# Fourier mixer on eight cores: order and banks of two layers, twelve loads of x, bias scaling on GpSimd, weight scaling in parts

## The edit

The first layer's matmuls for the 64 outputs now come before those for the 128, and their relus, rests and the DMA that repeats them follow that order; the two banks trade places. The last chunk of the second layer writes banks 0 and 1. Of the next image's stage A, 4 groups (before: 6, one of them ahead of the last second layer) come before stage E. x is loaded and summed in 12 pieces of 8 channels, not 16 of 6. The bias scaling moves from VectorE to GpSimd; there it stands before the first split of x, and for later images after the odd add of group 12. The first two splits of x of an image come one group earlier on GpSimd. The scaling of the weights, one block on VectorE after group 4, is cut into five parts (`bound_weights`, `find_weight_powers`, `scale_weights`, `split_second_weights`, `split_first_weights`, the old operations in nearly the old order) that stand between the copies of stage A. `find_scale` moves behind `rest_t1` of the last chunk.

```diff
--- before.py
+++ after.py
@@ -24,8 +24,7 @@
     GROUPS = C // GC
-    HEAD = 6
-    EARLY = 1
+    HEAD = 4
     LAG = 2
@@ -47,7 +46,7 @@
-    LOADS = 16
+    LOADS = 12
@@ -211,19 +211,19 @@
         def a_bank(n, g):
-            if n == 0 or g < 4:
+            if n == 0:
                 return bank(g % 4)
-            return bank(g % 2)
+            return bank((2, 3, 5, 4)[g] if g < HEAD else g % 2)
...
-            return (bank(0), bank(1)) if k == LAST - 1 else (bank(2), bank(3))
+            return (bank(0), bank(1)) if k == LAST - 1 else (bank(3), bank(2))
         def d_slots(k):
-            first = 4 + 2 * (k % 2)
+            first = 0 if k == LAST else 4 + 2 * (k % 2)
             return psum[:, first:first + 2, :].rearrange("p b (i c) -> p (b i) c", c=SLOT)
@@ -318,7 +318,7 @@
         def sums_at(k):
-            return range(max(2 * k - 3, 0), 2 * k - 1) if k < 5 else range(k + 2, min(k + 3, LOADS))
+            return range(max(k - 2, 0), min(k - 1, LOADS))
@@ -349,7 +349,7 @@
                     return
-                sp.wait_ge(o_high, 3 * (n * NCH + k + 1))
+                sp.wait_ge(o_high, 3 * (n * NCH + k) + 2)
                 for rows, at, m in t2_halves(k):
@@ -429,6 +429,32 @@
+            def scale_bias(n):
+                pool.wait_ge(scale_ready, n + 1)
+                if n:
+                    pool.wait_ge(last_done, 2 * n)
+                halves = [(t, slice(row, row + 1), slice(row + 32, row + 33)) for t, row in zip(w2_t2_bias, (O_ROW, 0))]
+                row = slice(C, C + 1)
+                nc.gpsimd.tensor_scalar(w1_high[row, 0, :], b1_row[row, :], scale[n % 2][row, :], None, ALU.mult)
+                nc.gpsimd.tensor_scalar(b1_scaled[row, :], b1_row[row, :], scale[n % 2][row, :], None, ALU.mult)
+                for t, hi, lo in halves:
+                    nc.gpsimd.tensor_scalar(t[hi, :], b2_rows[hi, :], b2_high_by[n % 2][hi, :], None, ALU.mult)
+                    nc.gpsimd.tensor_scalar(b2_half[lo, :], b2_rows[lo, :], b2_high_by[n % 2][lo, :], None, ALU.mult)
+                    last = nc.gpsimd.tensor_scalar(b2_scaled[lo, :], b2_rows[lo, :], b2_low_by[n % 2][lo, :], None,
+                                                   ALU.mult)
+                last.then_inc(b_step, 1)
+                pool.wait_ge(b_step, 2 * n + 1)
+                nc.gpsimd.tensor_tensor(w1_rest[row, 0, :], b1_scaled[row, :], w1_high[row, 0, :],
+                                        ALU.subtract).then_inc(b1_ready, 1)
+                for t, hi, lo in halves:
+                    last = nc.gpsimd.tensor_scalar(b2_back[lo, :], b2_half[lo, :], -SPLIT, None, ALU.mult)
+                last.then_inc(b_step, 1)
+                pool.wait_ge(b_step, 2 * n + 2)
+                for t, hi, lo in halves:
+                    last = nc.gpsimd.tensor_tensor(t[lo, :], b2_back[lo, :], b2_scaled[lo, :], ALU.add)
+                last.then_inc(b2_ready, 1)
+                pool.wait_ge(b2_ready, n + 1)
@@ -436,15 +462,19 @@
                                         ALU.subtract).then_inc(added, 1)
+            scale_bias(0)
             split_x(0, 0)
             for n in range(IMAGES):
...
                         split_x(n, k + 2)
                 for g in range(GROUPS):
-                    if g >= GROUPS - 2 and n + 1 < IMAGES:
-                        split_x(n + 1, g - GROUPS + 2)
+                    if GROUPS - 3 <= g < GROUPS - 1 and n + 1 < IMAGES:
+                        split_x(n + 1, g - GROUPS + 3)
                     add_odd(n, g)
+                    if n + 1 < IMAGES and g == GROUPS // 2:
+                        pool.wait_ge(added, n * GROUPS + g + 1)
+                        scale_bias(n + 1)
         @block.tensor
@@ -469,11 +499,11 @@
                         pe.wait_ge(fx_ready, n + 1)
-                        pe.wait_ge(o_ready, n * NCH - 1)
+                        pe.wait_ge(o_ready, n * NCH)
                     elif g == 2:
-                        pe.wait_ge(o_ready, n * NCH)
-                    elif g >= 4:
-                        pe.wait_ge(y_ready, y_count(n, g - 4 if g < 6 else g - 2))
+                        pe.wait_ge(z_split, n * NZ - 2)
+                    elif g >= HEAD + 2:
+                        pe.wait_ge(y_ready, y_count(n, g - 2))
                 table = fx_scaled if n else fx
@@ -531,16 +561,16 @@
                 for q, (w, rows, part, v) in enumerate(terms):
-                    last = nc.tensor.matmul(t1_bank[:, 0:m * P], w[rows, part, 0:P], v[rows, part, 0:m * P],
-                                            start=q == 0, stop=q == len(terms) - 1)
+                    for o, first, end in ((slice(0, O_ROW), 0, half), (slice(O_ROW, P), half, m)):
+                        last = nc.tensor.matmul(t2_bank[o, 0:(end - first) * P], w[rows, part, P:P + O_ROW],
+                                                v[rows, part, first * P:end * P],
+                                                start=q == 0, stop=q == len(terms) - 1)
                 last.then_inc(c_done, 1)
...
                 for q, (w, rows, part, v) in enumerate(terms):
-                    for o, first, end in ((slice(0, O_ROW), 0, half), (slice(O_ROW, P), half, m)):
-                        last = nc.tensor.matmul(t2_bank[o, 0:(end - first) * P], w[rows, part, P:P + O_ROW],
-                                                v[rows, part, first * P:end * P],
-                                                start=q == 0, stop=q == len(terms) - 1)
+                    last = nc.tensor.matmul(t1_bank[:, 0:m * P], w[rows, part, 0:P], v[rows, part, 0:m * P],
+                                            start=q == 0, stop=q == len(terms) - 1)
                 last.then_inc(c_done, 1)
@@ -587,6 +617,9 @@
                     pe.wait_ge(u_ready, n * GROUPS + g - UB + 1)
+                elif g == 2 and n + 1 < IMAGES:
+
+                    pe.wait_ge(y_ready, y_count(n + 1, 3))
                 for c in range(GC):
@@ -599,9 +632,9 @@
                     pe.wait_ge(evened, n * GROUPS + g - UB + 1)
-                elif g != 1 and n + 1 < IMAGES:
-
-                    pe.wait_ge(y_ready, y_count(n + 1, 2 + g // 2))
+                elif n + 1 < IMAGES:
+
+                    pe.wait_ge(y_ready, y_count(n + 1, (0, 2, 1)[g]))
                 hi, lo = (u[g % UB][:].rearrange("p (c h) -> p c h", c=GC) for u in (u_hi, u_lo))
@@ -627,14 +660,11 @@
                         stage_c(n, k + 1)
-                    if k == LAST and n + 1 < IMAGES:
-                        for g in range(EARLY):
-                            stage_a(n + 1, g)
                     if k >= 0:
...
                 if more:
-                    for g in range(EARLY, HEAD):
+                    for g in range(HEAD):
                         stage_a(n + 1, g)
@@ -702,17 +732,17 @@
                 act.wait_ge(c_done, 2 * (n * NCH + k) + 1)
-                nc.scalar.activation(t1_high[k % 2][:, 0:m * P], t1_bank[:, 0:m * P], ACT.Relu).then_inc(o_high, 1)
-                act.wait_ge(c_done, 2 * (n * NCH + k) + 2)
-                for rows, at, m in t2_halves(k):
-                    nc.scalar.activation(t2_high[k % 2][rows, at * P:(at + m) * P], t2_bank[rows, 0:m * P],
+                for rows, at, h in t2_halves(k):
+                    nc.scalar.activation(t2_high[k % 2][rows, at * P:(at + h) * P], t2_bank[rows, 0:h * P],
                                          ACT.Relu).then_inc(o_high, 1)
                 if k in REPEATED_AT_ONCE:
-                    act.wait_ge(o_high, 3 * (n * NCH + k + 1))
-                    for rows, at, m in t2_halves(k):
-                        other, cols = slice(P - rows.stop, P - rows.start), slice(at * P, (at + m) * P)
+                    act.wait_ge(o_high, 3 * (n * NCH + k) + 2)
+                    for rows, at, h in t2_halves(k):
+                        other, cols = slice(P - rows.stop, P - rows.start), slice(at * P, (at + h) * P)
                         nc.scalar.activation(t2_high[k % 2][other, cols], t2_high[k % 2][rows, cols],
                                              ACT.Copy).then_inc(t2_at_once, 1)
+                act.wait_ge(c_done, 2 * (n * NCH + k) + 2)
+                nc.scalar.activation(t1_high[k % 2][:, 0:m * P], t1_bank[:, 0:m * P], ACT.Relu).then_inc(o_high, 1)
@@ -779,15 +809,12 @@
-                if more:
-                    for g in range(EARLY):
-                        split_y(n + 1, g)
...
-                    for g in range(EARLY, HEAD):
+                    for g in range(HEAD):
@@ -892,28 +926,6 @@
-            def scale_bias(n):
-                if n:
-                    dve.wait_ge(last_done, 2 * n)
-                halves = [(t, slice(row, row + 1), slice(row + 32, row + 33)) for t, row in zip(w2_t2_bias, (O_ROW, 0))]
-                for t, hi, lo in halves:
-                    nc.vector.tensor_scalar(t[hi, :], b2_rows[hi, :], b2_high_by[n % 2][hi, :], None, ALU.mult)
...
@@ -933,18 +945,19 @@
-            def rest_o(n, k):
```

(75 more changed lines are left out.)

## What the kernel has to compute

```python
xs = jnp.fft.rfft2(x, axes=(1, 2))                  # x: (4, 128, 128, 768), float32
xs = xs.reshape(B, H, W // 2 + 1, 8, 96)            # 8 heads of 96 channels
xr, xi = jnp.real(xs), jnp.imag(xs)
o1r = relu(xr @ w1[0] - xi @ w1[1] + b1[0])         # each head has its own 96 x 96 weights
o1i = relu(xi @ w1[0] + xr @ w1[1] + b1[1])
o2r = o1r @ w2[0] - o1i @ w2[1] + b2[0]
o2i = o1i @ w2[0] + o1r @ w2[1] + b2[1]
z = softshrink(o2r, 0.01) + 1j * softshrink(o2i, 0.01)
out = jnp.fft.irfft2(z.reshape(B, H, W // 2 + 1, 768), s=(H, W), axes=(1, 2)) + x
```

## Where the time went without the edit

| | before |
|---|---|
| time, median of 3 runs | 661.25 us (660.83 to 664.09) |
| the profiled execution's own time | 659.05 us |
| its span, slowest core (7) | 657.2 us (633.8 to 657.2 over the cores) |
| granted TensorE clock, core 7; core 5, the fastest | 0.936; 0.986 |
| TensorE matmul busy (PE) | 608.7 us (93%) |
| VectorE busy (DVE) | 531.1 us (81%) |
| ScalarE busy (ACT) | 455.4 us (69%) |
| GpSimd busy (POOL) | 340.7 us (52%) |

### One profiled run, no edit

The page is one execution under the profiler, slowest core; times in us unless marked ns, Lnnn a source line. Parts: engine busy times, 40 slices in busy tenths (PEclk is TensorE's granted clock), DMA queues, the critical chain, the costliest instruction groups (busy, mean ns, idle before and its releaser), DMA issues. The chain is left out here.

```text
span 657.2 us, 16543 instructions; the slowest of 8 cores (633.8 to 657.2 us)
## 1 busy us (share of the span) xinstructions
PE 608.7 (93%) x6480; PEld 514.2 (78%) x6480; DVE 531.1 (81%) x1157; ACT 455.4 (69%) x849; POOL 340.7 (52%) x410
## 2 busy tenths in 40 slices
PE   5788999999999899998999899999899899999795
PEld 4786878778998776776998777777898787776694
DVE  1665676768889878988999878998899968997697
ACT  5444776667666678887776668887776746776584
POOL 3006445450254965662154975663054886664198
PEclk9977888888899999999999999999999999999699
DMA  8931443000166665212176654412075700000045
GB/s 227 258 110 52 119 142 87 9 13 5 52 203 184 206 180 157 87 47 75 32 236 188 216 164 134 132 47 77 1 226 178 255 27 16 14 14 13 16 182 189
DMA packets 45367, 75.08 MB, mean 114 GB/s; under 512 B 7685, under 2 KB 15594, under 8 KB 45290
## 3 DMA queue, kind: packets, MB, share of 16 engines
q1 hardware_dynamic: 45280, 74.03, 37.1%
q10 hardware_dynamic: 10, 0.00, 0.0%
HBM read 44.98 MB, written 25.17 MB: 107 GB/s over the span
## 5 line engine op out<-in xcount | busy, mean ns | idle before, releaser
L427 POOL TENSOR_TENSOR rest<-xs,high 96x512 f16<-96x512 f32 (+2 forms) x136 | 148.5, 1111 | 46.4 <-ACT high L698 41.6
L422 POOL CAST high<-xs 96x1024 f16<-96x1024 f32 x60 | 62.0, 1033 | 116.0 <-PE banks L541 72.4
L435 POOL TENSOR_TENSOR ring<-ring,above 128x252 f32<-128x252 f32 x72 | 48.4, 673 | 126.9 <-DVE ring L996 126.0
L956 DVE SCALAR_TENSOR_TENSOR banks<-banks,scaled,above 128x768 f32<-128x768 f32 (+1 forms) x60 | 60.7, 1012 | 43.5 <-ACT above L723 43.5
L479 PE MATMUL banks<-fx_scaled,xt 128*128 128x128 f32 x576 | 78.6, 284 | 3.6 <-DVE yt L919 3.6
L479 PEld LDWEIGHTS banks<-fx_scaled,xt 128*128 128x128 f32 x576 | 72.0, 198 | 5.9 <-DVE yt L919 5.1
L593 PE MATMUL banks<-gh_high,zt 128*128 128x128 f16 x384 | 72.3, 225 | 2.6 <-DVE zt L979 2.6
L579 PE MATMUL banks<-w_t_high,t_high 128*128 128x192 f16 x260 | 66.2, 255 | 7.6 <-DVE zt L967 6.3
L594 PE MATMUL banks<-gh_rest,zt 128*128 128x128 f16 x384 | 72.3, 225 | 0.0
L595 PE MATMUL banks<-gh_low,zt 128*128 128x128 f16 x384 | 72.2, 224 | 0.0
L509 PE MATMUL banks<-fh_high,yt 128*128 128x128 f16 x384 | 68.9, 223 | 3.4 <-DVE xs L934 2.5
(11 more groups left out here) (162 smaller groups left out, 1887.6 us busy)
## 6 DMA issues: line engine op xcount, KB each, us to landing
xt<-x SPq DMA_DIRECT2D x64, 384.0 KB, 4.2
ring<-x SPq DMA_DIRECT2D x72, 256.0 KB, 3.9
out<-ring SPq DMA_DIRECT2D x72, 256.0 KB, 3.1
out<-xt SPq DMA_DIRECT2D x24, 256.0 KB, 2.0
t_high<-t_high SPq DMA_DIRECT2D x116, 32.0 KB, 1.9
zt<-w SPq DMA_DIRECT2D x1, 192.0 KB
zt<-w SPq DMA_DIRECT2D x1, 144.0 KB
mir<-mirror SPq DMA_DIRECT2D x1, 128.0 KB, 14.5
```

What stands on the lines that cost most here:

```text
L422: nc.gpsimd.tensor_copy(high[k % 2][0:C, :, 0:m * P], xs[k % 2][:, :, 0:m, :].rearrange("c r k m -> c r (k m)")).then_inc(x_high, 1)
L427: last = nc.gpsimd.tensor_tensor(rest[k % 2][:, part, 0:m * P], xs[k % 2][:, part, 0:m, :].rearrange("c k m -> c (k m)"), high[k % 2][0:C, ...
L956: nc.vector.scalar_tensor_tensor(d, d, lam[n % 2], above[:, 0:m, :], ALU.add, ALU.min).then_inc(z_ready, 1)
```

## Timing with the edit

New time over old: 0.970, so faster.

The changed kernel took 641.49 us (640.72 to 642.80, 4 runs) beside 661.29 us for the kernel before (660.83 to 664.09, 4 runs): a ratio of 0.970 with an interval of 0.967 to 0.973. It is 19.8 us faster, and lies under the forecast range. The number can't be understood without one thing: in the profile of the kernel before four cores stand at a lower granted TensorE clock, and on a chip where all its cores keep their clock it takes 640.2 us.

A forecast was written before the change was run, and what follows sets the result against it. TensorE, busy for 93% of the span, was taken to set the end; gap terms of 3.3 + 1.3 + 6.0 + 2.4 + 0.5 = 13.5 us, less 2, off 661.25 gave 649.8 us, between 643.5 and 656.5.

The forecast's parts named there:

- TensorE sets the end, so the change gains only what it closes of TensorE's gaps: Whole kernel: TensorE, busy for 93% of the span, sets the end; its work stays the same, so only closed gaps count.
- Weight scaling in parts, 3.3 us: At the start: TensorE stands 3.6 us for the copy behind the one-block weight scaling; spreading it gives back about 3.3 us.
- Biases on GpSimd, a gain of 1.3 us at the start and part of 6.0 us in the inverse stages: Start: 1.3 us of the 2.4 us wait for VectorE's combine; inverse stages of images 1 to 3: 2.0 us back each.
- The rival that GpSimd takes about 1 us for each operation: Thirteen one-partition operations hold x's first split and, three times, odd adds for 13 us: about 667 us; slower got 0.04.
- One sum of x a chunk, 2.4 us: Chunks: twelve longer ScalarE sums, one a chunk, make the loop about 5.2 us; 1.2 us back in each of two images.
- Nothing at the end of the chunks, 0.5 us in all: End of the chunks: nothing expected, as operands come from the same VectorE queue; at most 0.5 us in the last image.
- The sum, 13.5 us less 2: Whole kernel: 3.3 + 1.3 + 6.0 + 2.4 + 0.5 us off 661.25, less 2 us for gaps reopening behind another wait.

## Afterwards

### Why the prediction was wrong

The main cause of the measured 19.8 us is TensorE's granted clock, and the part of the change that acts on it is the weight scaling. In one block on VectorE it stops TensorE for 3.6 us at 21 to 25 us, on all eight cores; with it, in most executions of three of the four comparisons, two to four cores (once six) went to a low clock, in the profile of the kernel before a granted clock of 0.81 for some 160 us, and each loses some 20 us (656.7 against 633.8 us in one execution of one program). Over all kernels run, 29 of 51 executions with the block had such cores and 0 of 26 with the scaling in parts. With the block back in the changed kernel, 4 of 6 executions fell, that is had such cores, on one chip and the median was 664.1 us; on the same chip the kernel before fell in 4 of 7 (median 656.0 us) and, with the scaling in parts as its only change, in 0 of 4 (635.1 us). Where no core falls, the whole change is worth nothing: 640.6 us after on one chip, 640.2 us before on another, and on one and the same chip the spans of the cores that kept their clock average 636.3 us after and 636.6 us before.

Step by step:

- **"TensorE sets the end, so the change gains only what it closes of TensorE's gaps": this step failed.** It held the pace of the work fixed. The granted clock, 0.936 on core 7 and 0.986 on core 5, and spans from 633.8 to 657.2 us lay in the table of the profile before and got no term and no rival. A forecast that asked what the time is if the four cores come up would have had 640 us as a case before any gap was counted. The Trainium skill, page "TensorE: Matmul & The Clock Gate", section "Seeing it yourself", tells of a peak-current limiter that takes a whole die to 13/16 of full clock once three of its cores run dense matmuls and holds it while the load lasts. The level agrees with the 0.81 in the traces. The extent doesn't: in the profile before two cores of each die fell and two did not (means of 0.936 to 0.943 against 0.979 to 0.986) under the same program, the level ended after some 160 us with TensorE busy all the time before and after, and in ten executions of the changed kernel no core's mean lay under 0.97, though all eight do the same matmuls; the measurement decides.
- **Weight scaling in parts, 3.3 us:** the mechanism was right (TensorE's 3.6 us wait for the copy behind the block is gone), but where no core falls to 0.81 the part alone gave 5.0 us. A stretch at 0.50 behind the wait is gone with it: from 24 to 30 us core 5 did 36 matmuls in the kernel before and 56 with the scaling in parts. At the 9 to 10 matmuls a us of this stretch at full clock that is, by estimate, some 2 us, of which the end of the wait takes 0.3. The effect on the level of 0.81 was not seen either.
- **Biases on GpSimd, a gain of 1.3 us at the start and part of 6.0 us in the inverse stages: wrong sign.** One operation on one partition was priced at 0.35 us from VectorE; on GpSimd most take 0.76 us, and thirteen of them in a row 10.1 us. At the start TensorE waits 7.5 us for the split behind them; in three images the odd adds are late, ScalarE waits 5.6 us for their buffer, VectorE 5.4 us for ScalarE, TensorE 3.1 us for VectorE. With the biases back on VectorE the changed kernel took 626.6 us, so the move costs some 14 us (640.6 less 626.6, on two chips). On core 5 these waits are some 10 us longer than with the biases on VectorE; stretches at 0.50 behind them, as from 196 to 198 us with 16 matmuls where 30 ran at full clock soon after, are part of the rest. The rival that GpSimd takes about 1 us for each operation and holds the splits and odd adds for 13 us had described this; its 667 us started from the 661 us of the lower clock. The Trainium skill, page "GPSIMD Engine Reference", section "3.1 Elementwise — side-by-side cycle accounting", gives an addition on long rows 1.96 times VectorE's time on GpSimd; here the scaling of 192 elements took 0.76 against mostly 0.31 us, 2.5 times.
- **One sum of x a chunk, 2.4 us:** about right. With x loaded and summed in twelve pieces as the only change the kernel took 637.1 us against 640.2 us where no core fell, 3.1 us less, and in the changed kernel the chunks that had two sums come every 5.17 us instead of 5.96 us.
- **Nothing at the end of the chunks, 0.5 us in all:** too low. With the new orders and banks alone, the block, the 16 pieces and VectorE's biases as before, the cores that kept their clock took 631.4 us in the mean against 636.6 us before, 5.2 us less; the one execution without a fallen core took 635.85 us against 639.21 us. The argument held in the gap itself: on core 5, TensorE waits 2.6 and 0.9 us there in the changed kernel, where before it was 0.4, 1.7 and 1.0 us. The gain lies elsewhere, part of it in the next image's first chunks, which have 1.4 us of gaps with the new orders alone where they had 2.1. The rest stays open.
- **The sum, 13.5 us less 2:** all parts but the biases give 13.6 us, and that is luck: up to 7.3 us of the forecast sum were for the biases, and the other parts gave more than their terms. The two large misses, a cost of 14 us for GpSimd and a gain of some 20 us from the clock, partly cancel, and still left the result 8.3 us under the forecast of 649.8 us.

What stays open: how the block brings the level of 0.81 on. That it does so by the stop is argued, not shown: no run has the stop without the block. The longer stop of 7.5 us that the GpSimd chain makes at 40 to 47 us doesn't bring the level on. At the first the DMA engines are busy all the time (a share of 1.00 from 20 to 24 us), at the second hardly at all; but in one execution of the changed kernel two cores went to 0.81 at about 607 us, some 12 us behind a stop with a DMA share of 0.00, so busy DMA engines at the stop aren't needed. The low clock began as late as eleven or twelve us after a stop. Nor is it known why one chip lowered the clock in 1 of 16 executions of kernels with the block and another in 10 of 11 of the kernel before.

### What to carry to other kernels

Read the granted clock and span of every core before counting gaps: if cores of one program differ by 20 us, a change worth nothing in work can show as 3%, and one chip's comparison can't tell the two apart. Do long setup work of a vector engine in pieces between the copies that TensorE waits for: a stop cost more here than its length. Small operations on one partition are no cheap filler for GpSimd: price them by a GpSimd row, and count how many buffers stand between its pause and the engine that needs them.

### What the runs showed of the hardware

- Cores fell in neighbouring pairs (0 and 1, 2 and 3, 6 and 7): of the 25 executions that have fallen cores and a list of them, 14 had one pair, 10 the two pairs of one die, one three pairs. Where one pair fell, the other pair of its die kept means of 0.96 and more.
- The level of 0.81 lasted some 160 us on all three pairs that can be followed to its end: 22 to 181 us and 29 to 189 us on two pairs of cores of the kernel before, about 35.5 to 195 us on a pair of the kernel with the new orders alone. It ended with TensorE busy all the time.
- Deeper cases exist: one execution of the kernel before took 716.0 us, with four cores at means of 0.807 to 0.817, so the level held for nearly the whole run, and one of the changed kernel with the block back 693.4 us.
- Behind a long stop of TensorE the granted clock was often at 0.50 for some us: on six of the eight cores of the kernel before after the stop of 3.6 us (means of 0.50 to 0.72 from 24 to 30 us), and on core 5 of the kernel after from 196 to 198 us, behind a stop of 3.1 us.
- A GpSimd operation on 1 x 192 took 0.76 us (TENSOR_SCALAR) and 0.55 to 0.6 us (TENSOR_TENSOR), its addition over 128 x 252 only 0.67 us and its subtraction over 96 x 512 1.16 us: the time went with the length of the row, and one partition cost nearly as much as 128.
